# Output projection: chunk loads, bias terms and the weights' low part placed elsewhere

**Profiler page.** One profiled execution on the slowest core, in us unless ns is written; L12 is line 12 of the kernel. 1 busy time (PEld: TensorE's weight loads), 2 busy tenths in 40 slices (PEclk: granted clock), 3 DMA queues, 4 the chain that ended last, 5 costly groups with the idle time before them and its releaser, 6 DMA issues.

```text
span 1105.7 us, 38317 instructions
## 1 busy us (share of the span) xinstructions
PE 1003.0 (91%) x17326; PEld 831.5 (75%) x17326; DVE 753.4 (68%) x1151; ACT 686.2 (62%) x764; POOL 72.4 (7%) x83
## 2 busy tenths in 40 slices
PE   4997889898989999999949993999999999999996
PEld 2566889898989999999944663776776777677674
DVE  6996899999999999999968977332332333233232
ACT  4897999999898989899617771322232233223221
POOL 5320000000000000000000001100100010010000
PEclk9898899999999999999979995999999999999999
DMA  7783353534353535354136776973500010053000
GB/s 292 243 304 122 116 192 118 173 137 164 118 183 122 187 119 191 119 198 151 43 132 213 211 260 215 351 296 144 212 28 20 21 40 20 21 221 144 20 11 20
DMA packets 41865, 162.88 MB, mean 147 GB/s; under 512 B 6819, under 2 KB 7075, under 8 KB 33638
## 3 DMA queue, kind: packets, MB, share of 16 engines
q1 hardware_dynamic: 38438, 150.15, 37.5%
q0 software_dynamic: 3264, 10.28, 3.1%
HBM read 117.54 MB, written 42.88 MB: 145 GB/s over the span
## 4 chain that ended last, share of the span: by engine, by line
PE 42%; DVE 3%; issue 2%; DMA 2%; ACT 1%; POOL 0%; SPq 0%; DVEq 0%; POOLq 0%; ACTq 0%
PE psum L1506 18%; PE psum L1518 17%; PE psum L1448 3%; PE psum L1456 1%; PE psum L1486 1%; DMA stage<-in_L_ffn_w_dram 1%; PE psum L1440 1%; PE psum L1432 1%; DMA xg<-x_dram,from_now 0%; DVE wall L1065 0%; DMA out_dram<-y_sb,to_now 0%; PE psum L1446 0%; PE psum L1386 0%; DVE lo_hot L1194 0%; ACT wall L762 0%
## 5 line engine op out<-in xcount | busy, mean ns | idle before, releaser
L756 ACT ACTIVATE gm<-s1row,steep_bias 128x2048 int8<-128x2048 f32 x200 | 382.5, 1991 | 20.4 <-PE psum L1387 18.2
L1386 PE MATMUL psum<-bda,gm 128*128 128x99 bf16 x4096 | 330.2, 211 | 32.4 <-DVE gm L1032 24.8
L1386 PEld LDWEIGHTS psum<-bda,gm 128*128 128x128 fp8e4 x4096 | 323.7, 98 | 33.3 <-DVE gm L1032 28.0
L1387 PE MATMUL psum<-bdt,gm 128*128 128x66 f16 x3072 | 252.4, 196 | 1.4 <-issue 1.4
L1387 PEld LDWEIGHTS psum<-bdt,gm 128*128 128x128 fp8e4 x3072 | 245.3, 99 | 0.4 <-issue 0.4
L1506 PEld LDWEIGHTS psum<-xgT,wall 128*128 128x128 f16 x3648 | 207.5, 98 | 5.7 <-issue 1.4
L1506 PE MATMUL psum<-xgT,wall 128*128 128x128 f16 x3648 | 209.1, 220 | 1.2 <-DVE wall L1065 1.2
L827 ACT ACTIVATE hid<-psum,b_all 128x128 f32<-128x128 f32 x304 | 87.1, 368 | 189.7 <-PE psum L1506 189.6
L1518 PE MATMUL psum<-wall,hidT 128*128 128x512 f16 x912 | 202.9, 379 | 0.0
L1518 PEld LDWEIGHTS psum<-wall,hidT 128*128 128x128 f16 x912 | 87.6, 98 | 99.0
L1258 DVE SCALAR_TENSOR_TENSOR y_sb<-psum,b_all 128x512 f32<-128x512 f32 x19 | 13.2, 692 | 160.9 <-PE psum L1518 160.9
(11 more groups left out here) (220 smaller groups left out, 1073.1 us busy)
## 6 DMA issues: line engine op xcount, KB each, us to landing
stage<-in_L_ffn_w_dram SPq DMA_DIRECT2D x32, 1024.0 KB, 7.6
wall<-wsp SPq DMA_DIRECT2D x16, 2048.0 KB, 13.3
wsp<-pre_hl SPq DMA_DIRECT2D x48, 512.0 KB, 3.5
adj_in<-in_adj_dram SPq DMA_DIRECT2D x16, 1024.0 KB, 5.4
s1row<-s_dram SPq DMA_DIRECT2D x14, 1024.0 KB, 4.6
wsp<-wall SPq DMA_DIRECT2D x16, 512.0 KB, 6.4
x_in<-in_x_dram SPq DMA_DIRECT2D x16, 256.0 KB, 5.8
px<-in_x_dram SPq DMA_DIRECT2D x16, 256.0 KB, 2.9
```

The source lines that it names most:

```text
L756: act.activation(gm[j], s1row[h % 2][:, :], ACT.Relu, bias=steep_bias[:, j, h:h + 1], scale=STEEP).then_inc(step_ready, 1)
L1386: pe.matmul(sums[:, it, 0:WB], gm[j][:, it * P:(it + 1) * P].bitcast(fp8), src_a[:, j, :], start=False, stop=(j == NT - 1), skip_group_che ...
L1387: ins = pe.matmul(sums[:, it, WB:WB + WD], small[:, it * P:(it + 1) * P].bitcast(fp8), src_t[:, j, :], start=False, stop=(j == NT - 1), sk ...
```

**Old kernel.**

| what | before |
|---|---|
| median of 3 runs (lowest to highest) | 1107.34 us (1106.64 to 1111.22) |
| the profiled execution: its time, its span | 1107.39 us, 1105.7 us |
| TensorE matmul busy (share of the span) | 1003.0 us (91%) |
| TensorE weight load | 831.5 us (75%) |
| VectorE | 753.4 us (68%) |
| ScalarE | 686.2 us (62%) |
| GpSimd | 72.4 us (7%) |
| mean granted TensorE clock | 0.961 |

**Computes.**

```python
# x: (2048, 512), adj: (2048, 2048)
def gnn(x, ...):                       # called with layernorm(x)
    ...                                # 16 heads: masked softmax over adj
    hidden = jnp.einsum('hij,jhd->ihd', attn, seq).reshape(N, D_IN)
    hidden = hidden @ W_out + b_out
    return jax.nn.elu(hidden)

x = x + gnn(layernorm(x), ...)
x = x + moe(layernorm(x)[None], ...)[0]  # the expert of a row by the largest of 4 logits
```

**Patch.** It does the following.

- The first two chunk loads wait for the staging buffers' last pre-split and are issued before SyncE waits for the combined heads. The first two splits move from turns 0 and 1 to turns 1 and 2, the quarters from turn 3 to turn 4 on.
- The bias is split into two terms, not three; the operations leave the head before the last and stand between the reads of the last head's groups. The bias matmul has 128 rows, of which all but two are zero.
- The low part of `w_out` leaves the last head for turn 0. The projection's `hT` and `px` lie in another region, so `wo_f` is still whole then.
- In a turn ScalarE does the next tile's high part ahead of the transposed copy. It loads the Gelu table by a small activation ahead of the experts.

```diff
-    PARTS_AT = 3
+    PARTS_AT = 4
-    BIAS_TERMS = 3
-    BIAS_STEPS = 7
+    BIAS_TERMS = 2
+    BIAS_STEPS = 4
...
-        at[0] = wo_f_region
+        at[0] = bd_region
         hT = [sb(f"hT{b}", [P, 2, KC, P], fp16) for b in range(2)]
         px = [sb(f"px{b}", [P, D], fp32) for b in range(2)]
...
@@ SyncE @@
-            sp.wait_ge(comb_done, H)
-
             def load_chunk(c):
+                if c < EARLY:
+                    sp.wait_ge(pre_lo, PRE - 1 + c)
                 at_least(sp, w_lo_done, PARTS * (c - 1))
...
+            for c in range(EARLY):
+                load_chunk(c)
             for b in range(2):
                 sp.wait_ge(pre_stored[b], 32 * (PRE // 2))
+            sp.wait_ge(comb_done, H)
             for t in range(2):
                 sp.dma_start(px[t][:, :], x_t[:, t, :]).then_inc(px_loaded[t], 16)
-            for c in range(2 * EARLY):
+            for c in range(EARLY, 2 * EARLY):
                 load_chunk(c)
             for t in range(2, NT):
...
-                n, part = divmod(t + 2 - PARTS_AT, PARTS)
-                if n > 0 and part == 1:
-                    load_chunk(EARLY + n + 1)
-                if n > 0 and part == 2:
+                n, part = divmod(t - PARTS_AT, PARTS)
+                if n >= 0 and part == PARTS - 1:
+                    load_chunk(2 * EARLY + n)
+                if n > 0 and part == 0:
                     store_chunk(EARLY + n - 1)
...
-            for c in range(IN_TURNS - 1, IN_TURNS):
+            for c in range(IN_TURNS - 2, IN_TURNS):
                 store_chunk(c)
...
@@ GpSimd @@
-            pool.memset(scale_rows[:, :], SCALE).then_inc(consts0, 1)
+            pool.memset(scale_rows[:, :], 0.0).then_inc(consts0, 1)
             pool.wait_ge(consts0, 6)
+            pool.memset(scale_rows[0:BIAS_TERMS, :], -SCALE).then_inc(bo_clear, 1)
...
+            pool.wait_ge(factors, 10)
+            pool.memset(bo_terms[:, :], 0.0).then_inc(bo_clear, 1)
...
@@ ScalarE @@
                     if h == H - 1 and j == NT // 2:
                         act.wait_ge(wo_loaded, 16)
-                        act.wait_ge(bo_step, BIAS_STEPS)
                         act.activation(wo_hi[:, :, :], wo_f[:, :, :], ACT.Copy, scale=SCALE).then_inc(whi_done, 1)
...
             def last_stage(i, tile):
-                if 0 <= i < EARLY:
-                    chunk_hi(i)
+                if 1 <= i < 1 + EARLY:
+                    chunk_hi(i - 1)
                 if tile(-4):
...
+                if tile(1):
+                    t, b, k = tile(1)
+                    act.wait_ge(hn_done, t + 1)
+                    at_least(act, htr_done, t - 1)
+                    act.activation(h_hl[b][:, 0, :], hn[b][:, :], ACT.Copy, scale=SCALE).then_inc(h_hi_done, 1)
                 if tile(0):
...
-                if tile(1):
-                    t, b, k = tile(1)
-                    act.wait_ge(hn_done, t + 1)
-                    at_least(act, htr_done, t - 1)
-                    act.activation(h_hl[b][:, 0, :], hn[b][:, :], ACT.Copy, scale=SCALE).then_inc(h_hi_done, 1)
...
             chunk_hi(KC + 3)
+            act.activation(warm[:, :], eps1[:, :], ACT.Gelu_apprx_tanh)
...
@@ VectorE @@
-                    if h == H - 2 and jp == 3:
-                        bias_terms()
-                    if last and jp == 5:
-                        split_out()
...
-            for g in range(GROUPS):
+            dve.wait_ge(consts, 12)
+            dve.tensor_scalar(later[:, :], row_no[:, :], N + 1.5, None, ALU.is_gt).then_inc(bo_step, 1)
+            dve.wait_ge(bo_loaded, 16)
+            dve.wait_ge(bo_clear, 2)
+            dve.tensor_scalar(rows(bo_up), rows(bo_in), SCALE, SCALE, ALU.mult, ALU.add).then_inc(bo_step, 1)
+            read_group(H - 1, 0)
+            dve.wait_ge(bo_step, 2)
+            dve.tensor_copy(rows(bo_hi), rows(bo_up)).then_inc(bo_step, 1)
+            read_group(H - 1, 1)
+            dve.wait_ge(bo_step, 3)
+            dve.scalar_tensor_tensor(rows(bo_terms), rows(bo_hi), later[0:BIAS_TERMS, :], rows(bo_up), ALU.mult, ALU.subtract).then_inc(bo_step, 1)
+            for g in range(2, GROUPS):
                 read_group(H - 1, g)
             for k in range(2):
                 combine(H - 1, k)
...
@@ VectorE, last_stage, after tile(1) @@
+                if i == 0:
+                    split_out()
+                    dve.tensor_scalar(from_first[:, :], row_no[:, :], -float(N + 1), None, ALU.add).then_inc(first_row, 1)
+                    dve.wait_ge(srw_mm, 1)
+                    dve.tensor_copy(rw_sum[:, :], bank[6][:, NT * E:(NT + 1) * E]).then_inc(route, 1)
...
-                if 0 <= i < EARLY:
-                    chunk_lo(i)
+                if 1 <= i < 1 + EARLY:
+                    chunk_lo(i - 1)
...
             dve.wait_ge(comb_done, H)
-            dve.tensor_scalar(from_first[:, :], row_no[:, :], -float(N + 1), None, ALU.add).then_inc(first_row, 1)
-            dve.wait_ge(srw_mm, 1)
-            dve.tensor_copy(rw_sum[:, :], bank[6][:, NT * E:(NT + 1) * E]).then_inc(route, 1)
             pipeline(dve, *LAST_STAGE, last_stage)
...
@@ TensorE, last_stage @@
                     pe.wait_ge(hT_done, t + 1)
+                    if t == 0:
+                        pe.wait_ge(bo_step, BIAS_STEPS)
+                        pe.wait_ge(wlo_done, 3)
                     at_least(pe, elu_done, t - 2)
-                    pe.matmul(out_bank(t), scale_rows[0:BIAS_TERMS, :], bo_terms[0:BIAS_TERMS, :], start=True, stop=False)
+                    pe.matmul(out_bank(t), scale_rows[:, :], bo_terms[:, :], start=True, stop=False)
...
-            pe.wait_ge(wlo_done, 3)
-            pe.wait_ge(bo_step, BIAS_STEPS)
             pipeline(pe, *LAST_STAGE, last_stage)
```

More of the change, by code:

```diff
@@ L131, in gat_moe_kernel @@
         warm = sb("warm", [P, 1], fp32)
-        later = sb("later", [P, 2], fp32)
+        later = sb("later", [P, 1], fp32)
         list_no = sb("list_no", [P, 2 * FRONT], fp32)
@@ L220, in gat_moe_kernel @@
         bo_terms = sb("bo_terms", [P, D], fp16)
+        bo_hi = sb("bo_hi", [P, D], fp16)
         tables_region = at[0]
-        at[0] = wo_f_region + 4 * KC * D
+        at[0] = wo_f_region + 6 * KC * D
         bo_in = sb("bo_in", [P, D], fp32)
         bo_up = sb("bo_up", [P, D], fp32)
[L225 to L228, removed]
-        at[0] = wo_f_region
+        assert at[0] <= tables_region - 4 * D
+        at[0] = bd_region
         hT = [sb(f"hT{b}", [P, 2, KC, P], fp16) for b in range(2)]
         px = [sb(f"px{b}", [P, D], fp32) for b in range(2)]
-        assert at[0] == wo_f_region + 4 * KC * D
+        assert at[0] <= bd_region + WHOLE
         at[0] = bd_region + WHOLE
@@ L360, in gat_moe_kernel @@
         out_mm, zneg_done, ez_done, elu_done, x1_done = (sem(n) for n in ("out_mm", "zneg_done", "ez_done", "elu_done", "x1_done"))
+        bo_clear = sem("bo_clear")
         bo_step, tried, first_row = sem("bo_step"), sem("tried"), sem("first_row")
@@ L989, in two_rows, with rows @@
                 return a[:, j:j + 2, :].rearrange("p a n -> p (a n)").bitcast(i32)
[L991 to L1003, removed]
+            def rows(a):
+                return a[0:BIAS_TERMS, :]
             def split_out():
```

**Outcome.** The kernel now needs 1.5% less time.

| what | before | after |
|---|---|---|
| median of 4 runs (lowest to highest) | 1107.8 us (1106.64 to 1111.22) | 1091.97 us (1090.66 to 1093.06) |
| ratio, 95% interval | | 0.9852 [0.9827, 0.9876] |
| the profiled execution: its time, its span | 1107.39 us, 1105.7 us | 1091.52 us, 1089.8 us |
| TensorE matmul busy | 1003.0 us | 996.3 us |
| VectorE, ScalarE busy | 753.4, 686.2 us | 750.8, 686.4 us |

A forecast was written before the change was run, and what follows sets the result against it. The prediction took TensorE as bounding engine of the attention sums and output projection, with VectorE's work left between them. Its terms, 7 + 2.5 - 0.7 = 8.8 us, gave 1098.5 us, range 1094.0 to 1103.0.

The forecast's parts named there:

- 7 us in the handover: Between attention sums and output projection: the first expert chunk's load leaves the chain, 7 of 7.1 us kept.
- 2.5 us in the last two heads: Last head and the one before: VectorE loses 2.3 and 2.8 us of work; TensorE idle time returns, 1.3 and 1.2 us.
- 0.7 us given back: Losses: about 0.4 us for bias operations between group reads, 0.3 us for a chunk split part and a store.
- the 6.4 us: End of combine to second transposes, VectorE's work: normalising two tiles, output weights' low part, second tile's low part; before 13.5 us.
- 0.4 us for bias operations between the group reads: Last head: the two bias operations placed between the group reads cost about 0.4 us.
- 0.3 us after the last turn: After the last turn, near the row gather: one more chunk split part and a 1 MB store cost 0.3 us.
- The feared counter-effect: Four filling turns: TensorE stays at low clock, 1.55 us each; store delays gather 3 us; 9.2 us lost, 1107.7 us.

**Why the gain was nearly twice the forecast.**

The forecast was 1098.5 us (1094.0 to 1103.0), from 7 us in the handover, 2.5 us in the last two heads and 0.7 us given back. The time was 1091.97 us. Direction and main cause were right; the term for the heads was too small, and two terms were missing.

- **The main cause: the load and split of the first expert chunk left the row ahead of the first projection.** The forecast held that 13.5 us from the end of the combine to the second tile's transposes would become about 6.4, and that 7 us of it would stay. It became 6.3 us (563.54 to 569.80). From the combine to the first projection the trace shows 15.17 us before and 7.81 after: 7.4 us, the largest term of all. With nothing changed but the two loads issued early, that stretch fell by 6.8 us. With the loads put back late in the changed kernel it kept its 7.82 us, but the chain of load, ScalarE's and VectorE's split came back behind the second tile and cost 2.5 to 3.8 us there. So either edit, issuing early or splitting a turn later, takes the load's wait from ahead of the first projection. With the early issue alone the split stays in that row; with the later split alone the wait moves behind the second tile.
- **Failed: the price of TensorE's waits in the last two heads.** The forecast called TensorE the bounding engine, saw it idle 1.65 and 2.29 us in two windows there, and took back 1.3 and 1.2 us, 2.5 in all, with no reason for the share. The two heads became 2.21 and 3.87 us shorter, 6.1 in all. TensorE did not bound them alone: of the 30.46 us of the head with the bias terms it was busy 28.17 and VectorE 28.72, and its waits were for VectorE's masks. Over both heads its idle time fell from 5.2 to 1.0 us: four fifths of it came back, 4.2 us. The other 1.9 us is TensorE's own work, mostly in the first of the two, where the granted clock was 0.94 before and 1.00 after; the forecast noted the low clock and gave it no price. Some of this is chance: in another kernel with the same bias operations the clock stood at 1.00 and that head took 29.02 us. Over all traces of the study it was 29.02 and 30.46 us with 2.90 us of bias operations, 27.75 and 27.76 with a shorter form of 1.62 us, and 26.59 to 27.08 without. The other head was 22.19 to 22.21 us with the 2.28 us of the output weights' low part, and 20.00 to 20.12 without. For the low part the gain in the head was mostly paid again in the handover: with it put back, 2.19 us were lost and 1.54 won. The forecast had counted it at its new place, in the 6.4 us.
- **Missing: the order on ScalarE.** The forecast weighed VectorE's turn (3.9 us) against TensorE's and kept the handover's gain unchanged; it did not look at the ring that the order of the turn closed: a tile's high part stood behind the copy, Relu and Exp of the tiles ahead of it. From the first to the fifth projection the kernel took 18.27 us before and 15.09 after; with only that order put back, 18.00. Of the 3.18 us, 0.8 lie between the first projection and the second, where the clock has a part: TensorE left the low clock sooner than in most traces, and in two kernels that differ from the one after in nothing there the whole stretch took 16.42 and 16.38 us.
- **Missing: the height of the bias matmul.** The forecast said nothing of it. With 128 rows in place of three, each tile is 0.21 us shorter, and TensorE bounds the steady turns, so it counts: 2.27 us from the fifth to the sixteenth projection. With two rows put back, exactly these 2.27 us returned. For all 16 tiles 0.21 x 16 = 3.4 us is an estimate from above, since in the first turns of the kernel before TensorE did not set the pace.
- **What was to go back** was 0.4 us for bias operations between the group reads and 0.3 us after the last turn. The first cost nothing: the last head's stretch is 20.00 us with them and without, since VectorE waits for TensorE's groups there. The second was 0.6 us (sixteenth projection to logits, 11.48 us before and 12.07 after), or 1.0 against the 11.07 us of the kernel with the early loads alone. The row gather took 4.90 us against 4.96, so the added store didn't delay it. The activation table loaded ahead, of which the forecast says nothing, shows no gain: from the logits on both traces agree within 0.1 us.
- **The feared counter-effect**, TensorE at the low clock through the four filling turns, did not come: after the first tile the clock was back at its upper level (granted 1.00 from 574 us on), as the 2.59 us of the second tile's twelve products show (3.50 us in the first).

The terms of the trace are 18.3 us; 2.4 us of them are hidden by earlier heads that happened to take longer in the profiled execution. How much of the 15.8 us of the medians such chance adds or hides is open; the ratios of the single runs have intervals of some 1.9 to 2.8 us to either side and can't settle it.

**What to carry to other kernels.**

Before pricing work that leaves an engine, take the whole stretch that held it, not a window, and count how long the engine that waits for it stands idle there, and at what clock it works after the waits. Here four fifths of that idle time came back, and some of the slower work with it; taking 2.5 us of it without a reason was the mistake. In a software pipeline, follow one tile through all engines' program orders: an operation that is needed next turn and queued behind the oldest tile's work closes a ring; moving it to the front cost nothing here. And when one edit takes a wait off and another moves it, measure each alone, since their gains need not add: the early load was worth 6.8 us by itself and 2.5 to 3.8 us beside the later split.

**What the runs showed of the hardware.**

- In both kernels that had one, a matmul of few rows among full ones was dearer than a full one: with two rows of 128, the stream took 0.54 us from the transposes to it and 0.32 us to the next matmul (with three rows 0.55 and 0.32), with 128 rows, most of them zero, 0.45 and 0.21 us. The cause is not shown. The Trainium skill, TensorEngine Tiling (Array Packing), Key Properties, says that changing the tiling mode drains TensorE; the two gaps of 0.1 us would fit that, but no run here shows whether the mode changes at this matmul.
- How long the low clock lasted after the handover varied between kernels that differ in nothing there. After TensorE's wait the granted clock stood at 0.50, the lower level (1.2 GHz). In the kernel after, it averaged 0.75 from 572 to 574 us, and the first projection and the transposes behind it took 4.42 us; with the bias operations moved back into a head it was still 0.50 from 574 to 576 us, and the same work took 5.79 us. So one microsecond of such a stage, read from a single trace, is not a property of the kernel.
